# A vision tower in one launch: the convolution's last 64 channels with high and low weights in one stationary tile

## What was changed

The weights of the last 64 channels lie as [high 64 | low 64] in one tile. One matmul with that tile and the high patches gives high*high in partitions 0 to 63 of bank 1 and low*high in 64 to 127; a second one adds high*low to the first 64. Six matmuls per chunk become five. ACT copies the upper half of bank 1 to SBUF (`tail_sum`, in the room of `biased`), DVE adds lower half and bias, and the tail's three parts are made from that sum. The tail's matmuls now come first in a chunk, so that its sum can begin before the chunk's last three. Besides: the loads of the first two slots' rows are issued by SyncE ahead of the last half's `load_h2`; `xn_t.rest` is copied from `xn_t.both` in SBUF, not from PSUM; `turn_att(g, 1)` stands before `gqk(b)`; `x_lo_out` waits for each high part by itself; `gates(0)` stands earlier in DVE's order.

```diff
 # SyncE, loop over the halves h
+            if h == HALVES - 1:
+                for (a, b), part in zip(PARTS, sent):
+                    for k in range(TOPK):
+                        sp.wait_ge(part[k], 16 * (b - a))
+                sp.wait_ge(table_ready, 1)
+                load(0, 0)
+                load(1, 1)
...
                 load_h2(h)
                 if h < HALVES - 1:
                     store(h - 1)
...
-        (the same waits, load(0, 0), load(1, 1) after the loop)
         store(HALVES - 2)
 # ACT
         def conv_out(g, j):
+            least(act, v_done, 2 * g)
             if j == 0:
-                act.wait_ge(conv_done, g + 1)
+                act.wait_ge(tail_done, g + 1)
+                least(act, kv_done, EC * (g - 1))
+                act.activation(tail_sum, psum[TAIL:P, 1, :], ACT.Copy).then_inc(tail_moved, 1)
+                act.wait_ge(chunk_done, KP * g + KP)
+                act.activation(tok.hi[:], psum[:, 0, :], ACT.Identity, bias=b_conv[:, 0:1]).then_inc(tok_hi, 1)
             else:
-                act.wait_ge(chunk_done, KP * g + KP)
-            ...
+                act.wait_ge(tail_ready, g + 1)
+                act.activation(tok.both[0:TAIL], tail_sum, ACT.Copy).then_inc(tok_hi, 1)
+                act.activation(tok.rest[0:TAIL], tail_sum, ACT.Copy).then_inc(tok_hi, 1)
 # TensorE, conv, for each chunk c
-                for j in range(2):
-                    ...
-                    for i, (w, x) in enumerate(((w_hi, x_hi), (w_lo, x_hi), (w_hi, x_lo))):
-                        m = mm(psum[0:(TAIL if j else P), j, :], w, x, c == 0 and i == 0, c == KP - 1 and i == 2)
+                if c < KP - 1:
+                    mm(psum[:, 1, :], pair, x_hi, c == 0, False)
+                    mm(psum[0:TAIL, 1, :], tail_hi, x_lo, False, False)
+                else:
+                    mm(psum[0:TAIL, 1, :], tail_hi, x_lo, False, False)
+                    mm(psum[:, 1, :], pair, x_hi, False, True).then_inc(tail_done, 1)
+                for i, (w, x) in enumerate(((w_conv_hi, x_hi), (w_conv_lo, x_hi), (w_conv_hi, x_lo))):
+                    m = mm(psum[:, 0, :], w[:, c, :], x, c == 0 and i == 0, c == KP - 1 and i == 2)
                 m.then_inc(chunk_done, 1)
 # TensorE, both(g)
             proj(g, 0)
+            turn_att(g, 1)
             gqk(b)
-            turn_att(g, 1)
 # DVE
         def tok_lo_out(g, j):
-            dve.wait_ge(tok_hi, 3 * g + (3 if j else 1))
-            ...
+            if j == 0:
+                dve.wait_ge(tail_moved, g + 1)
+                dve.scalar_tensor_tensor(tail_sum, psum[0:TAIL, 1, :], b_conv[0:TAIL, 1:2], tail_sum, ALU.add, ALU.add).then_inc(tail_ready, 1)
+                dve.wait_ge(tok_hi, 3 * g + 1)
+                least(dve, v_done, 2 * g)
+                dve.scalar_tensor_tensor(tok.lo[:], psum[:, 0, :], b_conv[:, 0:1], tok.hi[:].bitcast(F32), ALU.add, ALU.subtract).then_inc(tok_lo, 1)
+            else:
+                dve.wait_ge(tok_hi, 3 * g + 2)
+                dve.tensor_tensor(tok.both[TAIL:P], tail_sum, tok.both[0:TAIL].bitcast(F32), ALU.subtract).then_inc(tok_lo, 1)
 
         def xn_lo_out(g, j):
-            dve.wait_ge(xn_hi, 3 * g + (3 if j else 1))
+            dve.wait_ge(xn_hi, 3 * g + 1 + j)
```

More of the change, by code:

```diff
@@ L198, in tower @@
     conv_at = kept.at
-    w_conv_hi = kept("w_conv_hi", [P, KP, EMB], F32R)
-    w_conv_lo = kept("w_conv_lo", [P, KP, EMB], F32R)
+    w_conv_hi = kept("w_conv_hi", [P, KP, P], F32R)
+    w_conv_lo = kept("w_conv_lo", [P, KP, P], F32R)
+    w_conv_tail = kept("w_conv_tail", [P, KP, 2, TAIL], F32R)
     patch_hi = kept("patch_hi", [P, RING, GT], F32R)
@@ L344, in tower @@
     chunk_done = sem("chunk_done")
-    conv_done, qk_done, v_done = sem("conv_done"), sem("qk_done"), sem("v_done")
+    qk_done, v_done = sem("qk_done"), sem("v_done")
     scores_done, probs_turned, pv_done = sem("scores_done"), sem("probs_turned"), sem("pv_done")
@@ L366, in tower @@
     logits_read, coef2_step = sem("logits_read"), sem("coef2_step")
+    tail_done, tail_moved, tail_ready = sem("tail_done"), sem("tail_moved"), sem("tail_ready")
+    tail_sum = biased[0:TAIL].rearrange("p s n -> p (s n)")
     dve_passed, pe_passed = sem("dve_passed"), sem("pe_passed")
@@ L597, in _ @@
                 load_w1(1 + W1_LOADS.index(h))
[L598 to L603, removed]
         store(HALVES - 2)
@@ L789, in _ @@
         load_w2(range(4, NE - 1))
+        pool.wait_ge(x_hi, 3 * (HALVES - 1))
         pool.wait_ge(x_lo, 2 * (HALVES - 1))
@@ L844, in conv_out @@
         def conv_out(g, j):
+            least(act, v_done, 2 * g)
             if j == 0:
-                act.wait_ge(conv_done, g + 1)
-            else:
-                act.wait_ge(chunk_done, KP * g + KP)
[L849 to L852, removed]
+                act.wait_ge(tail_done, g + 1)
[3 more added lines that the diff above has]
+                act.activation(tok.hi[:], psum[:, 0, :], ACT.Identity, bias=b_conv[:, 0:1]).then_inc(tok_hi, 1)
+            else:
+                act.wait_ge(tail_ready, g + 1)
+                act.activation(tok.both[0:TAIL], tail_sum, ACT.Copy).then_inc(tok_hi, 1)
+                act.activation(tok.rest[0:TAIL], tail_sum, ACT.Copy).then_inc(tok_hi, 1)
         def q_a_out(g):
@@ L906, in xn_t_out @@
             least(act, uv_done, 9 * g)
-            for part in ([xn_t.hi[:]] if j == 0 else [xn_t.both[0:TAIL], xn_t.rest[0:TAIL]]):
-                act.activation(part, psum[0:part.shape[0], 6 + j, :], ACT.Copy).then_inc(xn_hi, 1)
+            part = xn_t.both[0:TAIL] if j else xn_t.hi[:]
+            act.activation(part, psum[0:part.shape[0], 6 + j, :], ACT.Copy).then_inc(xn_hi, 1)
+            if j == 1:
+                act.wait_ge(xn_hi, 3 * g + 2)
+                act.activation(xn_t.rest[0:TAIL], xn_t.both[0:TAIL].bitcast(F32), ACT.Copy).then_inc(xn_hi, 1)
         def tanh_of(g, k):
@@ L1144, in _ @@
         act.wait_ge(patch_weights_in, 32)
-        act.activation(w_conv_hi[:], w_conv_raw, ACT.Copy).then_inc(w_conv_rounded, 1)
+        act.activation(w_conv_hi[:], w_conv_raw[:, :, 0:P], ACT.Copy).then_inc(w_conv_rounded, 1)
+        act.activation(w_conv_tail[:, :, 0, :], w_conv_raw[:, :, P:EMB], ACT.Copy).then_inc(w_conv_rounded, 1)
         round_patches(0)
@@ L1220, in conv @@
                 pe.wait_ge(patches_split, KP * g + c + 1)
-                for j in range(2):
-                    w_hi, w_lo = w_conv_hi[:, c, cut(j)], w_conv_lo[:, c, cut(j)]
-                    x_hi, x_lo = patch_hi[:, c % RING, :], patch_lo[:, c % RING, :]
-                    for i, (w, x) in enumerate(((w_hi, x_hi), (w_lo, x_hi), (w_hi, x_lo))):
-                        m = mm(psum[0:(TAIL if j else P), j, :], w, x, c == 0 and i == 0, c == KP - 1 and i == 2)
-                    if j == 0 and c == KP - 1:
-                        m.then_inc(conv_done, 1)
+                x_hi, x_lo = patch_hi[:, c % RING, :], patch_lo[:, c % RING, :]
+                pair, tail_hi = w_conv_tail[:, c].rearrange("p a n -> p (a n)"), w_conv_tail[:, c, 0, :]
+                if c < KP - 1:
[6 more added lines that the diff above has]
+                    m = mm(psum[:, 0, :], w[:, c, :], x, c == 0 and i == 0, c == KP - 1 and i == 2)
                 m.then_inc(chunk_done, 1)
@@ L1599, in last @@
                     rank(1)
-        pe.wait_ge(w_conv_split, 1)
+        pe.wait_ge(w_conv_split, 2)
         conv(0)
@@ L1704, in rotary_tables @@
             dve.wait_ge(rows_copied, 2)
+            dve.wait_ge(tok_hi, 3)
             for q in range(2):
@@ L1826, in kern_out @@
             least(dve, kv_done, EC * g)
+            dve.wait_ge(tok_hi, 3 * min(g + 2, G) if isinstance(g, int) else 3 * g + 6)
             dve.scalar_tensor_tensor(biased[:], psum[:, 7, :].rearrange("p (s n) -> p s n", n=P), 1.0 / L,
@@ L2043, in x_lo_out @@
         def x_lo_out(h):
-            dve.wait_ge(x_hi, 3 * h + 3)
+            dve.wait_ge(x_hi, 3 * h + 1)
             least(dve, hs_done, HP * h)
             dve.tensor_tensor(xs_t.lo[:], x3_in[h % 2][:, 0, :], xs_t.hi[:].bitcast(F32), ALU.subtract).then_inc(x_lo, 1)
+            dve.wait_ge(x_hi, 3 * h + 2)
             dve.tensor_tensor(xs_t.both[TAIL:P], x3_in[h % 2][0:TAIL, 1, :], xs_t.both[0:TAIL].bitcast(F32), ALU.subtract).then_inc(x_lo, 1)
@@ L2165, in last @@
             silu(g, 0)
+            gates(0)
             ys_out(1, (0,))
@@ L2174, in last @@
             silu(g, 4)
-            gates(0)
             logits_out(b)
@@ L2239, in _ @@
         dve.wait_ge(w_conv_rounded, 1)
-        dve.tensor_tensor(w_conv_lo[:], w_conv_raw, w_conv_hi[:].bitcast(F32), ALU.subtract).then_inc(w_conv_split, 1)
+        dve.tensor_tensor(w_conv_lo[:], w_conv_raw[:, :, 0:P], w_conv_hi[:].bitcast(F32), ALU.subtract).then_inc(w_conv_split, 1)
+        dve.wait_ge(w_conv_rounded, 2)
+        dve.tensor_tensor(w_conv_tail[:, :, 1, :], w_conv_raw[:, :, P:EMB], w_conv_tail[:, :, 0, :].bitcast(F32), ALU.subtract)\
```

(1 more changed line is left out.)

## The program it belongs to

```python
t = conv(x, conv_w, stride=16) + conv_b            # 4096 tokens x 192, K = 3*16*16 = 768
q, k, v = t @ wq.T + bq, t @ wk.T + bk, t @ wv.T + bv
h = softmax(q @ k.T * scale) @ v @ wo.T + bo        # 12 heads, 64 tokens per image
h = h + gated_attention(layernorm(h))               # uv, rope, relu(qk)^2, output product
h = h + ffn(layernorm(h))                           # 2 of 8 experts per token, and a shared one
```

## Baseline

| | us |
|---|---|
| median of 3 runs | 933.1 (932.67 to 935.12) |
| profiled execution, its own time | 932.99 |
| span of that execution | 931.2 |
| PE busy | 858.9 (92%) |
| DVE busy | 583.5 (63%) |
| ACT busy | 454.0 (49%) |
| POOL busy | 316.8 (34%) |
| ACT: `tok.hi`, `tok.both`, `tok.rest`, median of one | 0.688, 0.682, 0.669 |
| DVE: `tok.lo`, low part of `tok.both`, median of one | 0.751, 0.744 |

### Its profile

One profiled execution on the slowest core, in us unless ns is written; L12 is line 12 of the kernel. 1 busy time (PEld: TensorE's weight loads), 2 busy tenths in 40 slices (PEclk: granted clock), 3 DMA queues, 4 the chain that ended last, 5 costly groups with the idle time before them and its releaser, 6 DMA issues. The chain is left out here.

```text
span 931.2 us, 18516 instructions
## 1 busy us (share of the span) xinstructions
PE 858.9 (92%) x5700; PEld 790.0 (85%) x5701; DVE 583.5 (63%) x1190; ACT 454.0 (49%) x922; POOL 316.8 (34%) x420
## 2 busy tenths in 40 slices
PE   5888999999989999999899999989999999999994
PEld 3667888888878787887889999879999999999994
DVE  3667868577685776867876578854444444444441
ACT  4445455354554536445544334345555555555551
POOL 3012022130211303113066377603444544444442
PEclk9999999999999999999999999999999999999997
DMA  7610033060320604822332489742333333333221
GB/s 253 199 69 1 1 124 133 0 255 0 153 102 0 255 0 175 305 99 88 105 108 84 145 280 305 251 163 52 46 49 51 50 49 50 51 51 52 38 38 18
DMA packets 53200, 98.85 MB, mean 106 GB/s; under 512 B 10163, under 2 KB 43541, under 8 KB 50197
## 3 DMA queue, kind: packets, MB, share of 16 engines
q1 hardware_dynamic: 36916, 77.87, 25.5%
q0 software_dynamic: 14448, 18.06, 10.5%
q10 hardware_dynamic: 1792, 2.36, 0.7%
HBM read 72.36 MB, written 48.40 MB: 130 GB/s over the span
## 5 line engine op out<-in xcount | busy, mean ns | idle before, releaser
L1676 PE MATMUL psum<-w_sb,h_t 128*128 x852 | 144.8, 326 | 0.0
L815 POOL DMA_INDIRECT out<-y_slot,tokens x71 | 111.3, 1568 | 95.0 <-ACT y_slot L1177 62.7
L1676 PEld LDWEIGHTS psum<-w_sb,h_t 128*128 128x128 f32 x852 | 137.5, 190 | 0.0
L657 POOL TENSOR_TENSOR coef<-coef,minus_half 128x4 f32<-128x4 f32 x8 | 8.2, 1021 | 246.6 <-DVE coef L1793 246.6
L139 PE MATMUL psum<-xs_t_hi,ws_hi 128*128 128x256 f32 (+1 forms) x291 | 83.7, 287 | 3.4 <-DVE xs_t_both L2047 2.1
L139 PE MATMUL psum<-xs_t_rest,ws_rest 97*128 97x256 f32 (+1 forms) x291 | 82.8, 284 | 0.0
L139 PE MATMUL psum<-xs_t_both,ws_both 128*128 128x256 f32 (+1 forms) x291 | 82.5, 284 | 0.0
L139 PE MATMUL psum<-xs_t_lo,ws_hi 128*128 128x256 f32 (+1 forms) x291 | 82.4, 283 | 0.0
L139 PE MATMUL psum<-xs_t_hi,ws_lo 128*128 128x256 f32 (+1 forms) x291 | 81.9, 282 | 0.0
L2261 DVE TENSOR_SCALAR h_t<-psum 128x512 f32<-128x512 f32 (+1 forms) x39 | 25.1, 644 | 76.6 <-PE psum L139 76.6
L738 POOL DMA_INDIRECT slot_rows<-w_sb,rows x64 | 65.9, 1030 | 19.6 <-issue 17.8
(11 more groups left out here) (299 smaller groups left out, 2435.8 us busy)
## 6 DMA issues: line engine op xcount, KB each, us to landing
slot_rows<-pad_rows SPq DMA_DIRECT2D x8, 3104.0 KB, 14.3
w_sb<-patches SPq DMA_DIRECT2D x7, 1536.0 KB, 6.6
w<-w SPq DMA_DIRECT2D x8, 1152.0 KB, 8.8
x_slot<-slot_rows SPq DMA_DIRECT2D x32, 194.0 KB, 2.5
w_sb<-w POOLq DMA_DIRECT2D x8, 576.0 KB, 7.1
out_rows<-h_of_groups SPq DMA_DIRECT2D x16, 192.0 KB, 2.8
out<-out_rows SPq DMA_DIRECT2D x16, 192.0 KB, 3.4
h_of_groups<-h SPq DMA_DIRECT2D x6, 384.0 KB, 2.5
```

The source lines that it names most:

```text
L657: step(pool.tensor_tensor(coef[:, 1, :], coef[:, 0, :], minus_half[:], ALU.pow))
L815: pool.indirect_dma_start(out=d["out"], out_offset=bass.IndirectOffsetOnAxis(ap=tokens[:, at:at + 1], axis=0), in_=y_slot[:, at, 1, :], in ...
L1676: m = pe.matmul(psum[:, row_tiles(s)[j], 0:EMB], h_t[par][:, c, P * j:P * j + P], w2[:, bass.ds(e, 1), c, :].rearrange("p a n -> p (a n)") ...
```

## On the chip

Faster: a run takes 1.3% less time than it did.

The changed kernel takes 922.73 us (median of 4 runs, 920.24 to 926.49), the kernel before 934.11 us (4 runs, 932.67 to 939.61): a ratio of 0.9872, 95% interval 0.9842 to 0.9902. The profiled execution took 923.47 us; its span is 921.5 us, 9.7 us less than before.

What follows compares the result with a forecast made beforehand. TensorE, busy 92% of the span, was taken to bound the convolution; 7.8 (convolution) + 0.7 (order, third parts) + 3.1 (row loads) = 11.6 us, 933.1 to 921.5 us, range 917.0 to 926.5 us in eight cases of ten.

Steps and rivals of the forecast that it cites:

- one matmul of six less: Convolution on TensorE: 48 matmuls of 0.23 us removed, 11.0 us, of which 7.8 us shows over seven groups.
- the four chunks that stand before the last projection: Chunks 0 to 3 of the convolution in seven later groups, bounded by TensorE: full gain, 0.92 us per group.
- the two behind it: Chunks 4 and 5, after the last projection, timed by the statistics chain: say 0.2 of their 0.46 us shows.
- The first of the eight: First group's convolution: its six saved matmuls are lost, since what follows waits 4.9 us for the weights' DMA.
- The added sum: Two ACT and DVE operations of about 0.7 us fit beside gau and ahead of xn; tokens come no later.
- The order of turn_att and gqk, and the third part from SBUF: In the pass: turn_att before gqk worth little; with the third parts read from SBUF, 0.7 us.
- the row loads: Slots' start: loads go out right after the store, at 603.79 not 613.93; TensorE's 3.56 us wait vanishes, 3.1 net.
- the waits behind: Slots' start: preparing the first slot's weights and rows may take back 0.5 us of the 3.56 us saved.

## Afterwards

### Why the prediction was right, and which of its terms were not

**The main cause: one matmul of six less, where TensorE bounds the pass.** The prediction took 0.23 us for each matmul removed, counted only the four chunks that stand before the last projection as full gain (0.92 us per group), and gave 0.2 for the two behind it, where the statistics chain sets the time: 7.8 us in seven groups. The part of the pass from DVE's last `probs_t` copy, which lets the convolution start, to the normalised input `xn` fell from 17.81 to 16.91 us, which is 0.90; with the convolution's change alone it fell by 0.92, and the part after it by another 0.18. Alone, that change shortens the pass from 57.40 to 56.22 us and the kernel to a ratio of 0.9914 (0.9884 to 0.9944); all the other moves without it give 0.9952 (0.9922 to 0.9983), and together 0.9872.

Not every group paid. The first of the eight gave nothing, as predicted: `q_a`, held there by the weights' DMA, starts at 25.15 us, before at 25.31. But of the seven later ones the pass from group 1 to group 2 gave next to nothing either (55.6 us before, 55.5 after), which the prediction did not have and no run explains. In the profile of the kernel with the convolution's change alone the tokens of group 7 came 6.6 us earlier (401.0 for 407.6), where the sum had 7.8.

That a matmul of 64 stationary columns costs as much as one of 128 is what makes the pairing pay: in the trace after, one with 64 and one with 128 are each followed by the next after 0.23 us (333.29 to 333.52 and 333.52 to 333.75). The Trainium skill, "TensorE: Matmul & The Clock Gate", section "Step-by-step: what each phase is for", says that throughput goes by the columns of the moving operand alone; the trace agrees, with 512 moving columns in 0.23 us for either.

**The added sum makes the tokens no later.** The prediction put the new operations of ACT and DVE beside the gau product and ahead of `xn`. After the last projection's output (ACT at 343.43 us; before at 347.23) the first q product starts 4.84 us later, before 5.03: it comes 0.19 us earlier, although TensorE's wait for the low part of the last 64 channels grew from 0.36 to 0.63 us. `xn` is held by POOL's coefficients in both (1.04 us after, 0.85 before), not by the tokens. No run has the sum by itself.

**The order of turn_att and gqk, and the third part from SBUF, were worth more than was given.** The prediction gave both together 0.7 us, because the convolution waits for DVE. The wait stayed (0.35 us), and DVE works without a break from the rope product to `probs_t`, but that part shrank by 0.13 us, 15.68 to 15.55, with all moves but the convolution's; that it is the order of `turn_att` and `gqk` is argued, as no run has it alone. In the same kernel the piece after `xn` fell by 0.14 us, where DVE's wait of 0.18 us for `xn_t.rest` is gone. That is 0.27 us a pass, by estimate 1.9 us in seven (0.27 times 7).

**The term that was mis-sized: the row loads.** The prediction's step was that the loads of the first two slots' rows go out right after the store and the 3.56 us of waiting vanish, 3.1 us net. They went out 2.7 us after the store, once the last scattered rows had landed, and then took 8.53 us, since 2.3 MB of the experts' second weights had been put into the DMA engines 0.9 us earlier: TensorE still waited 2.48 us, and from the shared expert's last half, half 15, to the end the gain was 1.1 us (323.0 to 321.9). With all moves but the convolution the wait was 3.48 us, hardly less than before. With those weights held until the rows were there, the slowest row load landed in 3.5 us and the wait was gone, and even then the end came only 1.7 us sooner than before, as TensorE next waited 1.4 us for DVE. So the prediction overlooked what else is in the DMA engines at that moment, and gave 0.5 us to the waits behind where 1.4 stood.

The Trainium skill, "DMA: Bandwidth & Descriptors", section "Queues, rings and completion order", says that a DMA engine takes turns between its queues packet by packet. The trace fits that: from 602 to 607 us, with both queues at work, they moved 415 and 414 of the profile's packets, but 1.70 and 0.31 MB, because the weights' packets are five times as large as the rows'. Whether the profile counts the page's packets is not shown.

**What filled the gap.** The sum was 11.6 us and the medians differ by 11.4, but not by the same terms, so that so close a match is in part luck. The profiled executions differ by 9.7: the groups gain 7.6 from the tokens of group 1 to those of group 7, the end from half 15 on, where the row loads act, 1.1, the stretch between them 3.5, and 2.5 are lost at the start. The last two hang in good part on where TensorE's clock fell to half, 1.2 GHz: at the start over the scores in the execution after and over the q, k and v products in the one before; in the last halves of the shared expert before (0.85 granted over 11.27 us) and not after (1.00 over 9.36 us). That is 1.9 of the 3.5 us; the other 1.6 lie ahead of it at an equal clock (189.28 to 187.68 us, 0.98 granted in both), and no run says which small move gave them. The late start need not be the change's: with the second weights held, the same instructions had the lower clock earlier and came out 2 us sooner, and a kernel with the start of before also came out late, at 41.3 us. Why the last halves kept the full clock is open in part: with the split waits of `x_lo_out` undone the lower clock came back there, and left the slots' start instead (922.31 us in one run, 922.73 with them); with those waits alone it stayed. In eight profiles the full clock is there when the split waits stand together with the other small moves, and only then.

### What to carry to other kernels

Where a product of split operands leaves half of the stationary columns empty, put the second term's weights into them: a moving operand streamed once serves both, and the addition goes to engines that wait anyway, as long as it ends before what they wait for. Before counting the gain, cut the pass into the parts that each engine bounds; only matmuls in TensorE's part count in full. An early load helps only if the DMA engines are free then: look at what other queues put in just before, above all in larger packets.

### What the runs showed that was not expected

- Two queues shared the DMA engines by packets and not by bytes (415 and 414 in 5 us): 388 KB of rows in packets of about 0.77 KB took 8.5 to 10.5 us behind 2.3 MB in packets of 4 KB, and at most 3.5 us with those held back.
- The same start, instruction for instruction, had the lower clock before the scores in one execution (0.69 granted from 20 to 31 us) and over them in another (0.58 from 31 to 38 us), and the first probs_t copy then came at 39.5 or at 41.5 us. Differences of 2 us at the start of one profile say nothing about a change.
- Taking such a stretch away in one place (1.9 us gained) went with one that stood in another: the kernel without the split waits of `x_lo_out` had it in the last halves and none at the slots' start, and took 922.31 us in one run, against 922.73 for the one that had it the other way round.
